# Two fused graph layers on one core: in the first layer, each batch's matmuls ordered by node tile, with both source tiles in a row, in place of four node tiles per source tile

## The diff under test

A batch of the first layer has eight matmuls with the high part and eight with the low part, one for each pair of source tile `j` (two) and node tile `t` (four). Before, `j` is the outer loop: four matmuls in a row share the moving operand and go to four PSUM banks. After, `t` is the outer loop: two matmuls in a row go to the same region of the same bank, and the moving operand changes from each matmul to the next. The number of instructions, their shapes, and the waits stay.

```diff
                 pe.wait_ge(hi_ready, k + 1)
-                for j in range(JB):
-                    for t in range(TILES):
+                for t in range(TILES):
+                    for j in range(JB):
                         at = j * GW + t * P
                         mm(acc1(q, t, 0, D + 2), hi[:, b % PARTS, at:at + P], xw[:, JB * b + j, :],
                            start=b == 0 and j == 0, stop=False, skip_group_check=True)
                 if k < NB - 3:
                     means(k + 3)
                 pe.wait_ge(lo_ready, k + 1)
-                for j in range(JB):
-                    for t in range(TILES):
+                for t in range(TILES):
+                    for j in range(JB):
                         at = j * GW + t * P
                         ins = mm(acc1(q, t, 0, D + 2), lo[:, b % PARTS, at:at + P], xw[:, JB * b + j, :],
                                  start=False, stop=False, skip_group_check=True)
```

## The program it belongs to

```python
# x: (8192, 256) f32; adj: (8192, 8192) f32, about 0.2% nonzero plus the diagonal; weight: (256, 256)
def layer0(h, adj, weight):
    xw = maximum(sign(h), 0) @ sign(weight).T
    return relu(adj @ xw)

def layer1(h, adj):
    mask = (adj > 0).astype(float32)
    mask = mask / maximum(sqrt(sum(mask * mask, axis=-1, keepdims=True)), 1e-12)
    inc = adj + mask
    return (inc @ h) / sum(inc, axis=-1, keepdims=True)

x = x + layer0(maximum(layernorm(x), 0), adj, weight)
x = x + layer1(maximum(layernorm(x), 0), adj)
```

## Baseline

| | |
|---|---|
| time, median of 3 runs | 2435.69 us (2434.87 to 2436.21) |
| profiled execution, its own time | 2436.13 us |
| its span | 2434.4 us |
| granted TensorE clock, mean | 0.998 of full speed |
| PE busy | 2412.9 us (99%) |
| PEld (weight loads) busy | 2165.5 us (89%) |
| DVE busy | 2277.6 us (94%) |
| ACT busy | 1487.2 us (61%) |
| POOL busy | 1231.8 us (51%) |
| chain that ended last, PE's share | 97% |
| of it L775 and L783, first layer | 20% and 19% |
| of it L831 and L837, second layer | 38% and 19% |

### Its profile

The page is one execution under the profiler, slowest core; times in us unless marked ns, Lnnn a source line. Parts: engine busy times, 40 slices in busy tenths (PEclk is TensorE's granted clock), DMA queues, the critical chain, the costliest instruction groups (busy, mean ns, idle before and its releaser), DMA issues.

```text
span 2434.4 us, 40051 instructions
## 1 busy us (share of the span) xinstructions
PE 2412.9 (99%) x14608; PEld 2165.5 (89%) x14608; DVE 2277.6 (94%) x3683; ACT 1487.2 (61%) x1571; POOL 1231.8 (51%) x524
## 2 busy tenths in 40 slices
PE   8999999999999999899999999999999999999999
PEld 8999999999999999888888888888888888888887
DVE  8999999999999999899999999999999999999997
ACT  7899999999999999744444344344334334334433
POOL 0000000000000000088998898889888888888987
PEclk9999999999999999999999999999999999999999
DMA  8888888888988988887767667676666666767663
GB/s 297 313 298 302 298 300 297 301 299 300 301 300 300 300 300 302 294 289 219 229 215 216 201 216 217 199 223 213 212 208 212 216 203 215 217 199 219 210 203 104
DMA packets 259029, 605.89 MB, mean 249 GB/s; under 512 B 85264, under 2 KB 117392, under 8 KB 258832
## 3 DMA queue, kind: packets, MB, share of 16 engines
q1 hardware_dynamic: 152064, 545.33, 67.9%
q10 hardware_dynamic: 106768, 58.01, 8.5%
HBM read 578.55 MB, written 24.71 MB: 248 GB/s over the span
## 4 chain that ended last, share of the span: by engine, by line
PE 97%; ACT 1%; DVE 1%; ACTq 1%; issue 0%; DMA 0%; POOL 0%; SPq 0%; DVEq 0%
PE ps L831 38%; PE ps L775 20%; PE ps L783 19%; PE ps L837 19%; PE ps L752 1%; PE ps L744 1%; ACT hi_ring L279 1%; ACTq L384 0%; ACT inc_ring L284 0%; DMA x_group<-x_t 0%; DVE ps L642 0%; DVE inc_ring L648 0%; POOL lo_ring L267 0%; ACT h_group L307 0%; PE ps L789 0%
## 5 line engine op out<-in xcount | busy, mean ns | idle before, releaser
L267 POOL TENSOR_TENSOR lo_ring<-inc_ring,hi_ring 128x1024 fp32r<-128x1024 f32 x512 | 1230.5, 2409 | 1189.2 <-ACT hi_ring L407 1175.2
L407 ACT ACTIVATE hi_ring<-inc_ring 128x1024 fp32r<-128x1024 f32 x512 | 542.3, 1062 | 837.3 <-DVE inc_ring L648 542.9
L831 PE MATMUL ps<-hi_ring,h_high 128*128 128x512 f32 x2044 | 796.3, 390 | 9.5 <-ACT hi_ring L407 9.5
L831 PE MATMUL ps<-hi_ring,xw_and_ones 128*128 128x512 f32 x2044 | 795.9, 389 | 0.0
L648 DVE TENSOR_TENSOR inc_ring<-adj_ring,ps 128x512 f32<-128x512 f32 x1024 | 657.0, 683 | 74.3 <-POOL lo_ring L267 71.2
L480 DVE TENSOR_TENSOR lo_ring<-adj_ring,hi_ring 128x1024 fp32r<-128x1024 f32 x512 | 623.0, 1219 | 49.2 <-ACT hi_ring L279 47.8
L642 DVE SCALAR_TENSOR_TENSOR ps<-adj_ring,ps 128x512 f32<-128x512 f32 x1024 | 658.8, 689 | 8.0 <-ACT ps L380 7.6
L775 PE MATMUL ps<-xw_and_ones,hi_ring 128*128 128x258 f32 x4096 | 580.5, 284 | 0.0
L783 PE MATMUL ps<-xw_and_ones,lo_ring 128*128 128x258 f32 x4096 | 578.5, 283 | 0.0
L279 ACT ACTIVATE hi_ring<-adj_ring 128x1024 fp32r<-128x1024 f32 x512 | 537.9, 1054 | 66.3 <-PE ps L783 55.3
L837 PE MATMUL ps<-lo_ring,h_high 128*128 128x512 f32 x2044 | 546.5, 389 | 0.3 <-POOL lo_ring L267 0.3
(11 more groups left out here) (74 smaller groups left out, 322.8 us busy)
## 6 DMA issues: line engine op xcount, KB each, us to landing
adj_ring<-adj_packed SPq DMA_DIRECT2D x1024, 512.0 KB, 4.4
x_group<-x_t SPq DMA_DIRECT2D x32, 256.0 KB, 3.9
x_group<-x ACTq DMA_DIRECT2D x16, 512.0 KB, 8.9
x_scratch<-x_group ACTq DMA_DIRECT2D x16, 512.0 KB, 6.1
x_group<-x_scratch ACTq DMA_DIRECT2D x64, 128.0 KB, 6.1
hlo_scratch<-h_lo ACTq DMA_DIRECT2D x15, 512.0 KB, 5.4
out<-x_group ACTq DMA_DIRECT2D x15, 512.0 KB, 5.5
xw_and_ones<-hlo_scratch ACTq DMA_DIRECT2D x7, 1024.0 KB, 11.2
```

Source lines behind the costliest of these rows:

```text
L267: nc.gpsimd.tensor_tensor(lo[:, s, :], inc[:, s % INCS, :], hi[:, s, :].bitcast(F32), ALU.subtract).then_inc(lo_ready, 1)
L407: nc.scalar.activation(hi[:, b % PARTS, :], inc[:, b % INCS, :], ACT.Copy).then_inc(hi_ready, 1)
L831: mm(acc2_t(q, f), part[:, JB * b + j, at:at + P], hi[:, b % PARTS, j * GW:(j + 1) * GW], start=b == 0 and j == 0 and part is hhi, stop=Fa ...
```

## Measured

New time over old: 1.0026, so close to no change.

The changed kernel takes 2441.59 us (median of 13 runs, 2440.75 to 2442.48) against 2435.02 us of the kernel before beside it (2434.39 to 2436.57). It is 6.6 us slower; the ratio is 1.0026, with a 95% interval of 1.0018 to 1.0034.

A forecast was written before the change was run, and what follows sets the result against it. The prediction took TensorE's step from one matmul start to the next to bound the kernel where the change acts. With no price or gain for the bank, the sum was 0: 2435.5 us, range 2428 to 2442 us.

The forecast's parts named there:

- TensorE bounds the kernel in the first layer, so the step from start to start is what counts: First layer: TensorE busy 99% of the span, no wait listed; eight matmuls take 0.95 to 0.97 us, 119 to 121 ns each.
- Two matmuls in a row that add into one region of one bank cost nothing: First-layer PSUM accumulation: no price and no gain seen for the bank, so 0.
- Weights are loaded anew for every matmul in either order: First-layer matmuls: weight loading is the same before and after; no cost was entered for it.
- The moving operand changes each time: First-layer matmuls: listed as one of only two things that move; no size of its own, sum 0.
- the second layer's last batch: Four high-part matmuls in a row add into one bank there, at the same step of about 227 ns as across banks.
- The small spread of the step: First layer, 1024 eights: all at 0.95 us would give back about 10 us, all at 0.97 us cost about 10 us.
- within 0.2%: Whole kernel: time changes by at most 0.2% either way; chance 0.68.
- The rival: First layer: 2 ns more on each of 4096 second matmuls, 2444 us; no own chance, slower by over 0.2% had 0.16.

## Afterwards

### Why the prediction was wrong

**The main cause.** The loss of 6.6 us (2435.02 to 2441.59) comes from the sequence of addresses at which the first layer's moving operand starts. That operand is a row of `xw`, one of two in each batch of 16 matmuls. The rows begin 1032 bytes apart, and with such starts the step from one matmul to the next isn't constant: a batch takes 1896 to 1938 ns in the old order and up to 1974 ns in the new one, in a pattern that repeats every 16 batches. The old order happens to lie below 1920 ns on average (1917) and the new one above it (1929): one of the layer's 16 groups takes 61.63 and 62.05 us, and 15 times 0.42 us is 6.3 us. Shown from both sides: with the moving operand alone in an alternating order, banks and weights as before, the kernel took 2440.19 us against 2435.14; with the starts put 1024 bytes apart, the old order took 2436.84 us and the new one 2436.83 us, so the difference between the orders is gone.

**TensorE bounds the kernel in the first layer, so the step from start to start is what counts.** Right. The loss of each group is a loss of step: TensorE lists no wait inside the layer's steady part in either trace, and the 6.3 us that the groups lose is nearly all of the 6.6 us that the kernel lost.

**Two matmuls in a row that add into one region of one bank cost nothing.** Right. With the bank pairs alone in place the kernel took 2434.77 us against 2435.14, and 14 groups took 862.9 us as before.

**Weights are loaded anew for every matmul in either order, so their order is free.** Right: with the weights' order alone changed the kernel took 2435.17 us against 2435.14. The Trainium skill, "TensorE: Matmul & The Clock Gate", section "Step-by-step: what each phase is for", says that weight loads and the moving operand have read ports of their own; the run agrees as far as it goes, since the order of the weight reads left the steps beside them as they were.

**"The moving operand changes each time" was named and then given no price.** This is the step that failed. The forecast listed two things that move, tested one of them (the bank) on the second layer's last batch, and put the sum at 0, so 2435.5 us. The new sequence of the moving operand's starts cost 0.42 us in each group, 6.3 us in 15 groups. The second layer's batch couldn't have shown that: its moving rows start 2048 bytes apart, and the second layer's steps are a regular 227 ns. Only the first layer has moving rows that start 1032 bytes apart.

**"The small spread of the step" was taken for something that might go either way.** The forecast did see that eight matmuls take 0.95 to 0.97 us and that this spread was worth some 10 us over the layer; the 6.6 us lie in that bound, and 2441.6 in the range of 2428 to 2442 us, just below its end; that is due to the width of the range and no merit of the sum. What it missed is that the spread was a signal. Set out by batch, it was the same in each group and repeated every 16 batches, which fits the row stride and neither ring. With that seen, the change was one to exactly what the spread hangs on, and "within 0.2%" no longer the likeliest case by far. Which way it would go couldn't have been read from the trace of before: no rule for a single address came out of the runs.

**The rival, a wait of the second matmul of a pair for the first one's sums,** gave 2444 us at a guessed 2 ns for each wait, close to the measured time, and is still wrong as a mechanism: after the change the step inside a pair was the shorter one, 118.8 against 122.4 ns, and the bank pairs alone cost nothing. A time that fits is no proof of the reason.

**What stays open.** Why a start costs more or less than another isn't known. It isn't a fixed price of the two rows: with rows 18 and 19 for all batches, each batch took 1920 ns, and not the 1973 ns of the one batch that reads them in the kernel after. It depends on what came before, and the difference lasts through all 16 matmuls of the batch. The size of the unit that counts is open too: the pattern's period and the regular kernels fit 256 bytes, and no run tried starts a smaller distance off. The moving operand alone gives 5.1 of the 6.6 us, in a sequence that is close to that of the change but isn't the same; that this makes the rest isn't shown. The kernel with 1024-byte starts and the right sums, which needs the two columns of ones elsewhere, was not built.

### What to carry to other kernels

Where TensorE's step is the limit, a spread of two per cent in it is worth a table by position before it is called noise: if the pattern is the same in every repeat, its period points at the cause (here 16 batches, the period of the row starts within 256 bytes). Here a reorder of matmuls was free where it left the sequence of the moving operand's starts alone or where these starts lay 1024 bytes apart; banks and weight blocks could be reordered at no price. To price one change that alters three things, run three kernels that each alter one: it took three runs to leave a single suspect.

### What the runs showed of the hardware

- The step between matmuls of 258 columns with float32 operands depends on the sequence of places at which the moving operand starts in its partition: 112 to 131 ns, case by case, for starts 1032 bytes apart, and 120 ns nearly throughout for starts 1024 bytes apart. The mean granted clock is 0.997 to 0.999 of full speed in all eight traces. The choice of starts moved a batch by up to 3% (1974 against 1920 ns).
- The same 16 matmuls, with the same rows, weights and banks, took 1973 ns in the kernel after and 1920 ns where all batches read these two rows. So a step can depend on reads that lie 16 matmuls back.
- The Trainium skill, "TensorE: Matmul & The Clock Gate", section "Back-to-back issue gap", gives N / 2.4 + 2.5 ns at full clock for an isolated matmul of N columns, and for a stream with a weight load before each matmul it has measured figures of about 81 ns at 128 columns and about 131 ns at 512. The start of the operand has no part in either. By the formula, an estimate, 258 columns would take 110 ns and 512 columns 216 ns. Here, in such a stream, the regular step is 120 ns for 258 columns and 227 ns for 512: neither fits, and the measurement decides.
- Irregular starts weren't simply worse: the old order on them takes 61.63 us for a group, and 61.75 us with the regular ones. Over 15 groups the trace with 1024-byte starts is 2.1 us longer than that of the kernel before, and the whole kernel took 1.7 us more (2436.84 against 2435.18 us).
- The steps repeat to the nanosecond or nearly so: 15 groups of the kernel before, and of the kernels with the banks alone or the weights alone changed, take 924.37 us in all three traces, although DMA traffic at some 300 GB/s and VectorE and ScalarE, both busy over 90% of the time, run beside them.
